# A decoder on one core: the self-attention stage and the last stage become one stage that shares a single extra PSUM bank, and the expert numbers are loaded into registers ahead of the loop

**Trace summary.** One profiled execution on the slowest core, in us unless ns is written; L12 is line 12 of the kernel. 1 busy time (PEld: TensorE's weight loads), 2 busy tenths in 40 slices (PEclk: granted clock), 3 DMA queues, 4 the chain that ended last, 5 costly groups with the idle time before them and its releaser, 6 DMA issues. The chain is left out here.

```text
span 1579.7 us, 22671 instructions
## 1 busy us (share of the span) xinstructions
PE 1216.5 (77%) x7378; PEld 695.5 (44%) x7378; DVE 1068.9 (68%) x2024; ACT 906.2 (57%) x1510; POOL 939.2 (59%) x1011
## 2 busy tenths in 40 slices
PE   4789889889887589999834776289999998456652
PEld 2234434434442335666632776145555554334421
DVE  1699999999989445667642565266767665258862
ACT  3686686687684146555502665046666667256663
POOL 1688998998988303444427245476666661146664
PEclk9699999999999899999967999589999999655555
DMA  4121231231220200000072300100000000100000
GB/s 140 63 94 41 94 108 45 90 103 48 86 94 20 84 16 7 11 10 11 1 219 71 82 26 24 40 11 12 15 16 15 12 9 10 40 14 21 14 14 20
DMA packets 60450, 73.11 MB, mean 46 GB/s; under 512 B 7216, under 2 KB 48880, under 8 KB 59952
## 3 DMA queue, kind: packets, MB, share of 16 engines
q1 hardware_dynamic: 56880, 65.03, 13.0%
q0 software_dynamic: 2304, 4.79, 0.8%
q10 hardware_dynamic: 1152, 1.85, 0.3%
HBM read 57.62 MB, written 14.04 MB: 45 GB/s over the span
## 5 line engine op out<-in xcount | busy, mean ns | idle before, releaser
L656 POOL TENSOR_TENSOR mb_g<-mb_h,mb_crep 128x1024 f32<-128x1024 f32 x128 | 300.4, 2361 | 57.5 <-DVE mb_h L587 48.7
L587 DVE TENSOR_TENSOR_SCAN mb_h<-mb_dA,mb_dBx 128x1024 f32<-128x1024 f32 x128 | 291.5, 2277 | 9.2 <-issue 8.6
L350 PE MATMUL mb_yps<-mb_g,mb_ident 128*128 128x512 f32 x512 | 250.0, 612 | 28.2 <-POOL mb_g L656 28.2
L580 DVE TENSOR_TENSOR mb_dBx<-mb_du,mb_dBx 128x1024 f32<-128x1024 f32 x128 | 155.0, 1211 | 40.9 <-POOL mb_du L688 31.5
L460 ACT ACTIVATE mb_dA<-mb_dl,mb_a_neg 128x510 f32<-128x510 f32 x256 | 166.4, 710 | 24.1 <-DVE mb_h L587 23.9
L2001 DVE TENSOR_REDUCE sa_mx<-sa_mps 128x3 f32<-128x384 f32 x256 | 130.5, 552 | 55.0 <-PE sa_mps L1811 52.6
L1928 ACT ACTIVATE sa_p<-sa_sps 128x384 f32<-128x384 f32 x256 | 112.2, 493 | 94.8 <-PE sa_sps L1827 93.1
L350 PEld LDWEIGHTS mb_yps<-mb_g,mb_ident 128*128 128x128 f32 x512 | 97.4, 194 | 122.7 <-issue 69.7
L1060 POOL TENSOR_TENSOR xa_e<-xa_e,xa_rc 128x1024 f32<-128x1024 f32 x32 | 60.9, 1902 | 135.0 <-DVE xa_rc L1021 135.0
L337 PE MATMUL mb_dBx<-mb_bc,mb_sel 128*128 128x512 bf16 x256 | 79.2, 393 | 11.2 <-DVE mb_h L587 11.0
L1018 DVE TENSOR_REDUCE xa_sm<-xa_e 128x16 f32<-128x1024 f32 x32 | 39.0, 1220 | 63.3 <-ACT xa_e L962 63.3
(11 more groups left out here) (407 smaller groups left out, 2994.2 us busy)
## 6 DMA issues: line engine op xcount, KB each, us to landing
mb_crep<-mb_c_rows SPq DMA_DIRECT2D x64, 512.0 KB, 3.9
ff_w<-ff_w_w SPq DMA_DIRECT2D x2, 2048.0 KB, 10.6
x_sorted<-ff_xs SPq DMA_DIRECT2D x1, 2640.0 KB, 12.6
ff_xs<-x_sorted SPq DMA_DIRECT2D x10, 264.0 KB, 5.1
mb_xt<-x SPq DMA_DIRECT2D x8, 256.0 KB, 4.1
x<-mb_xo SPq DMA_DIRECT2D x8, 256.0 KB, 2.3
xa_xt<-x SPq DMA_DIRECT2D x16, 128.0 KB, 2.1
sa_xt<-x SPq DMA_DIRECT2D x16, 128.0 KB, 2.1
```

Source lines behind the costliest of these rows:

```text
L350: m = pe.matmul(yps[:], ident[:], g[S % R][:, e, :], start=False, stop=(i == Q - 1 and e == 1))
L580: V.tensor_tensor(dBx[S % RP][:], du[j][:].unsqueeze(1).broadcast_to([P, 2, N]), dBx[S % RP][:], ALU.mult).then_inc(dBx_done, 1)
L587: V.tensor_tensor_scan(h[S % R][:].rearrange("p e n -> p (e n)"), dA[S % R][:].rearrange("p e b t -> p (e b t)"), dBx[S % RP][:].rearrange ...
L656: G.tensor_tensor(g[S % R][:], h[S % R][:], crep[:, 2 * i:2 * i + 2, :], ALU.mult).then_inc(g_done, 1)
```

**Old kernel.**

- median of 3 runs: 1588.74 us (1585.91 to 1589.31)
- profiled execution, time and span: 1581.66 us, 1579.7 us
- PE / PEld busy in the span: 1216.5 / 695.5 us
- DVE / ACT / POOL busy in the span: 1068.9 / 906.2 / 939.2 us
- mean granted TensorE clock: 0.878
- switch stage, main loop: from 871.8 us on
- self-attention, first transposes to last store: 1008.1 to 1360.3 us
- last stage, first to last store issued: 1439.1 to 1572.7 us

**Computes.**

```python
# stage mb: Mamba block; stage xa: cross attention to ctx, 16 heads of 64
# stage ff: switch feed-forward, one of 8 experts for each token, F = 512
x3 = layernorm(x2 + p_max * expert(x2))
# stage sa: causal self-attention with rotary positions, 16 heads of 8
q, k, v = rope(x3 @ WQ.T + bq), rope(x3 @ WK.T + bk), x3 @ WV.T + bv
x4 = layernorm(x3 + softmax(q @ k.T / sqrt(8), causal) @ v @ Wo.T + bo)
# last stage (tl): cross attention to ctx with one head of 128, then a quantised gated feed-forward
x5 = layernorm(x4 + softmax((ln(x4) @ Wq + bq) @ (ln(ctx) @ Wk + bk).T * 128**-0.5) @ (ln(ctx) @ Wv + bv) @ Wo + bo)
s  = 127 / max|x5|                       # for each token
xq = clip(round(x5 * s), -128, 127) / s
h  = silu(xq @ wq(w_gate).T) * (xq @ wq(w_up).T)     # wq: weights rounded to -1, 0, 1 times their mean
out = layernorm(x5 + act_quant(h) @ wq(w_down).T)
```

**Patch.** The last stage as a stage of its own is gone. `joint_stage` is the self-attention stage with 208 steps (before 176), and from step 52 on each tail unit of two sequences starts every 16 steps (`PERIOD`); `due(i, c, at)` gives the unit whose step number `at` falls on this step. Each step carries at most a few pieces of the tail. All tail matmuls write one bank `tb`, in a fixed order (`turns`), and each waits until the reader of the use before has emptied it. To make room for `tb` the maxima have two banks instead of three. The attention's result goes to SBUF (`x4`) and no longer through DRAM. A gate piece is half a tile (256 columns of gate and of up in one bank), with silu written as `g/2 * (1 + tanh(g/2))`: one tanh on ScalarE and two operations on VectorE. Rounded values are transposed in f32 and the rounding constant is taken off at the eviction, so that the GpSimd pass over the hidden values (`hq`) is gone. The tail's tiles are single where they had two to four buffers. In the switch stage the 40 expert numbers are loaded into registers before the loop: on PE and ACT 20 before the `Ahead` work and 20 after it, on DVE all 40 before `vector_keys`. Scratch tiles of `Ahead` now belong to the switch stage.

```diff
 class Ahead:    # only vo, wt, wmean, kk, c0 live on; the other tiles move to scratch(), held by the switch stage
...
@@ switch_stage, tensor (scalar alike) @@
+            pe.wait_ge(own, at("expert"))
+            expert_of = [pe.value_load(expert[0:1, n:n + 1], min_val=0, max_val=E - 1) for n in range(SLOTS // 2)]
             ahead.tensor(pe, ident, xps)
             pe.wait_ge(f_ld, 16 * len(experts))
-            pe.wait_ge(own, at("expert"))
+            expert_of += [pe.value_load(expert[0:1, n:n + 1], min_val=0, max_val=E - 1) for n in range(SLOTS // 2, SLOTS)]
...
             def outward(u):
-                ex = [pe.value_load(expert[0:1, 2 * u + t:2 * u + t + 1], min_val=0, max_val=E - 1) for t in range(2)]
...
@@ switch_stage, vector @@
+            expert_of = [dve.value_load(expert[0:1, n:n + 1], min_val=0, max_val=E - 1) for n in range(SLOTS)]
+
             ahead.vector_keys(dve, xps)
...
-def attn_stage(nc, x_in, x_out, w):
+def joint_stage(nc, x_in, x_out, w, wl, ready):
...
-    MR, XR, XBR, VR, KR = 3, 3, 6, 5, 3
+    MR, XR, XBR, VR, KR = 2, 3, 6, 5, 3
+    UB, F, ROUND, S = 2, ready.F, ready.ROUND, ready.S
...
+    TT, TU, FH = UB * NT, U // UB, F // 2
+    BASE, PERIOD = 8 * 6 + 4, 16
...
+        tb = s.ps("tb", [P, 512])
...
-        STEPS = [(i, c) for i in range(-2, U + 4) for c in range(PAIRS)]
+        STEPS = [(i, c) for i in range(-2, U + 8) for c in range(PAIRS)]
+        GATES = (11, 12, 13, 14, 15, 18, 19, 20)
+        MID = {5: ("weights", 0), 23: ("hidden", 0), 24: ("hidden", 2)}
+        END = {0: ("tokens", 0), 1: ("scores", 0), 5: ("values", 0), 10: ("rounded", 0), 23: ("hidden", 1),
+               24: ("hidden", 3), 25: ("down", 0), **{at: ("gate", n) for n, at in enumerate(GATES)}}
+        per_unit = {"gate": len(GATES), "hidden": TT}
+        emptied_by = {"tokens": yT_ev, "scores": scaled, "weights": eT_ev, "values": r5_done, "rounded": xqT_ev,
+                      "gate": h_done, "hidden": hT_ev, "down": r7_done}
+        def due(i, c, at):
+            u, rest = divmod(PAIRS * (i + 2) + c - BASE - at, PERIOD)
+            return [u] if rest == 0 and 0 <= u < TU else []
+        turns = [(u, name, n) for i, c in STEPS for where in (MID, END) for at, (name, n) in where.items()
+                 for u in due(i, c, at)]
+        def tail_bank(pe, u, name, n):
+            at = turns.index((u, name, n))
+            if at > 0:
+                v, last, k = turns[at - 1]
+                pe.wait_ge(emptied_by[last], v * per_unit.get(last, 1) + k + 1)
...
@@ tensor @@
-                ahead(pe, max_done, NH * u + 2 * a - 1)
+                ahead(pe, max_done, NH * u + 2 * a + 2 - MR)
...
+            def gate_up(u, n):
+                tail_bank(pe, u, "gate", n)
+                t, half = divmod(n, 2)
+                pe.wait_ge(xqT_ev, u + 1)
+                for k in range(2):
+                    m = pe.matmul(tb[:, k * FH:(k + 1) * FH], xqT[:, t * P:(t + 1) * P],
+                                  wt[:, k, half * FH:(half + 1) * FH], start=True, stop=True)
+                m.then_inc(gu_mm, 1)
+            def turn_hidden(u, t):
+                tail_bank(pe, u, "hidden", t)
+                pe.wait_ge(hr_done, TT * u + t + 1)
+                for k in range(FC):
+                    m = pe.transpose(tb[:, k * P:(k + 1) * P], hh[:, t, k * P:(k + 1) * P], ident[:])
+                m.then_inc(hT_mm, 1)
...
             for i, c in STEPS:
                 if on(i):
                     maxima(i, c)
                 us, a = scored(i, c)
                 if on(us):
                     scores(us, a)
+                for u in due(i, c, 5):
+                    turn_weights(u)
+                for u in due(i, c, 23):
+                    turn_hidden(u, 0)
...
+                for n, at in enumerate(GATES):
+                    for u in due(i, c, at):
+                        gate_up(u, n)
...
@@ scalar @@
+            def gate(u, n):
+                m = u * per_unit["gate"] + n
+                sc.wait_ge(gu_mm, m + 1)
+                ahead(sc, h_done, m - 1)
+                A(gt[m % 2][:], tb[:, 0:FH], ACT.Tanh, scale=gu[:, n // 2, 0:1]).then_inc(g_done, 1)
+            def take_hidden(u, t):
+                sc.wait_ge(hT_mm, TT * u + t + 1)
+                ahead(sc, down_mm, u)
+                A(hqT[:, t, :], tb[:], ACT.Identity, bias=neg_round[:, 0:1]).then_inc(hT_ev, 1)
...
@@ vector @@
+            def gated(u, n):
+                t, half = divmod(n, 2)
+                m = u * per_unit["gate"] + n
+                dve.wait_ge(g_done, m + 1)
+                then(V.scalar_tensor_tensor(gg[:], gt[m % 2][:], 1.0, tb[:, 0:FH], ALU.add, ALU.mult))
+                if half == 0:
+                    ahead(dve, hT_mm, TT * (u - 1) + t + 1)
+                V.scalar_tensor_tensor(hh[:, t, half * FH:(half + 1) * FH], tb[:, FH:F], gs[:, t:t + 1], gg[:], ALU.mult,
+                                       ALU.mult).then_inc(h_done, 1)
...
             for i, c in STEPS:
                 if c == 0 and on(i - 1):
                     negate(i - 1)
                 if on(i):
                     top_of(i, 2 * c), top_of(i, 2 * c + 1)
...
                 if c in (4, 5) and on(i - 2):
                     divide(i - 2, c - 4)
...
+                for n, at in enumerate(GATES):
+                    for u in due(i, c, at + 1):
+                        gated(u, n)
+                for u in due(i, c, 26):
+                    residual7(u)
...
-def tail_stage(nc, x_in, x_out, w, ahead):
...
```

More of the change, by code:

```diff
@@ L1709, in attn_stage @@
         shift = s.sb("shift", [P, NT])
-        xo = s.sb("xo", [P, NT, D])
+        bo_l = s.sb("bo_l", [P, D])
+        neg_round = s.sb("neg_round", [P, 1])
+        rounder = s.sb("rounder", [P, 1])
+        hw = s.sb("hw", [P, 2])
+        x4 = [s.sb(f"x4{k}", [P, TT, D]) for k in range(2)]
+        yb = s.sb("yb", [P, TT, D])
+        yT = s.sb("yT", [P, N])
+        istats = s.sb("istats", [P, TT, 6])
+        imv = s.sb("imv", [P, TT, 2])
+        irstd = s.sb("irstd", [P, TT])
+        e = s.sb("e", [P, TT, S])
+        emx = s.sb("emx", [P, TT])
+        esm = s.sb("esm", [P, TT])
+        erc = s.sb("erc", [P, TT])
+        eT = s.sb("eT", [S, N])
+        r5 = s.sb("r5", [P, TT, D])
+        stats5 = s.sb("stats5", [P, TT, 6])
+        mv5 = s.sb("mv5", [P, TT, 2])
+        rstd5 = s.sb("rstd5", [P, TT])
+        shift5 = s.sb("shift5", [P, TT])
+        x5 = [s.sb(f"x5{k}", [P, TT, D]) for k in range(2)]
+        am = s.sb("am", [P, TT])
+        scx = s.sb("scx", [P, TT])
+        gu = s.sb("gu", [P, TT, 2])
+        gs = s.sb("gs", [P, TT])
+        xr = s.sb("xr", [P, TT, D])
+        xqT = s.sb("xqT", [P, N], BF16)
+        gt = [s.sb(f"gt{k}", [P, FH]) for k in range(2)]
+        gg = s.sb("gg", [P, FH])
+        hh = s.sb("hh", [P, TT, F])
+        ham = s.sb("ham", [P, TT])
+        hsc = s.sb("hsc", [P, TT])
+        hs = s.sb("hs", [P, TT])
+        hqT = s.sb("hqT", [P, TT, F], BF16)
+        r7 = s.sb("r7", [P, TT, D])
+        stats7 = s.sb("stats7", [P, TT, 6])
+        mv7 = s.sb("mv7", [P, TT, 2])
+        rstd7 = s.sb("rstd7", [P, TT])
+        shift7 = s.sb("shift7", [P, TT])
+        xo = s.sb("xo", [P, TT, D])
         mps = [s.ps(f"mps{k}", [P, 512]) for k in range(MR)]
@@ L1771, in _ @@
             for i, c in STEPS:
-                if c == 4 and on(i - 3):
-                    sp.wait_ge(xo_done, i - 2)
-                    sp.dma_start(x_out[i - 3], xo[:]).then_inc(st, 16)
+                for u in due(i, c, 28):
+                    sp.wait_ge(out_done, u + 1)
+                    sp.dma_start(x_out[u], xo[:]).then_inc(st, 16)
                 if c == 7 and on(i + 2 + XR) and on(i + 2):
@@ L1891, in project_out, with turn_tokens, context_scores @@
                 m.then_inc(out_mm, 1)
+            def turn_tokens(u):
+                tail_bank(pe, u, "tokens", 0)
+                pe.wait_ge(xo_done, UB * u + UB)
+                for t in range(TT):
+                    m = pe.transpose(tb[:, t * P:(t + 1) * P], x4[u % 2][:, t, :], ident[:])
+                m.then_inc(yT_mm, 1)
+            def context_scores(u):
+                tail_bank(pe, u, "scores", 0)
+                pe.wait_ge(yT_ev, u + 1)
+                for t in range(TT):
+                    keys = (UB * u + t // NT) * S
+                    m = pe.matmul(tb[:, t * S:(t + 1) * S], yT[:, t * P:(t + 1) * P], kk[:, keys:keys + S],
+                                  start=True, stop=True)
+                m.then_inc(t_mm, 1)
@@ new lines, in turn_weights, with context_values @@
+            def turn_weights(u):
+                tail_bank(pe, u, "weights", 0)
+                pe.wait_ge(norm_done, u + 1)
+                for t in range(TT):
+                    m = pe.transpose(tb[0:S, t * P:(t + 1) * P], e[:, t, :], ident[:])
+                m.then_inc(eT_mm, 1)
+            def context_values(u):
+                tail_bank(pe, u, "values", 0)
```

(255 more changed lines are left out.)

579 lines of the change are left out of this document (74 added, 505 removed).

**Estimate beforehand.** TensorE was taken to bound full attention, latency the last stage. Attention 351 + tail 57 + gate waits 45 + other waits 20 + drain 50 + start 9 = 532, against 580: 48 us less, switch loop 5 less; 1535 us, range 1495 to 1580.

**Outcome.** The edit cost 4.4% of the run time.

The changed kernel takes 1653.99 us (1649.02 to 1665.25, 4 runs) against 1587.33 us: ratio 1.0439, 95% interval 1.0401 to 1.0477. The forecast was 1535 us, range 1495 to 1580, and faster with a chance of 0.84. It went the other way by 67 us.

The account below looks back on a forecast made before the run.

Parts of the forecast that it names:

- the bank's round trip: Joint stage, tail bank: a gate step takes 3.1 us instead of 2.3, 0.7 charged for each of 64, 45 us.
- the bad case: Joint stage, strongest rival: round trip takes 4 us a gate step, TensorE idles, 1605 us; chance of slower 0.13.
- all waits of the tail: Joint stage: 45 us for gate steps plus 20 for other turns of the bank and the lost maxima bank.
- the tail's TensorE work: Joint stage: tail matmuls and f32 transposes an estimated 65 us at full clock, 57 of them beside attention.
- the lost maxima bank and the other turns: Joint stage: other turns of the tail bank and the maxima bank given up cost 20 us.
- the drain: End of the joint stage: the last tail unit starts only when attention is over, about 50 us.
- TensorE as the bound in full attention: Self-attention before the change: TensorE is the full engine, 39.2 of 40 us busy at full clock.
- The switch stage: Switch loop: removing register loads gains some 14 us, loading them ahead delays its start by about 9, leaving 5.
- The way to the other side: Joint stage, strongest rival: 4 us a gate step, other pieces stall too, TensorE idles, 1605 us; chance of slower 0.13.

**Why the prediction was wrong.**

**The main cause.** The tail's matmuls share one PSUM bank, and the kernel got slower because VectorE empties that bank at the very end of its step, behind attention work that it could have done later. With the gating (two operations that read the bank, and the maximum over their result) moved to the front of VectorE's step, and nothing else touched, the time went from 1654.0 to 1589.5 us: 64.5 of the 66.7 us of the loss. The trace of the changed kernel has TensorE waiting 94.7 us for the second of these operations, which itself takes 0.48 us; the tanh that they need from ScalarE was late in only 17 of 64 cases. The next maxima stand behind the gate piece in TensorE's list, so that they come late as well: VectorE waited 75.7 us for them, and 20.6 with the gating first. In the two traces the stretch with the tail is 64 us shorter; 43 of them are idle time of TensorE and 21 are busy time, at a granted clock of 0.86 over the stretch against 0.89 with the gating first. The Trainium skill, page "PSUM — Partial Sum Buffer", section "Engine vs sequencer instructions", says that the queues of ScalarE, VectorE and GpSimd are strict FIFO. The trace agrees: in one step the tanh is done at 1195.43 us and its reader starts at 1199.47, with VectorE busy on other things between.

**The step that failed: the bank's round trip.** A gate step is a step in which TensorE also makes one gate piece in the tail's bank. The prediction put two maxima of 0.55 us and then two gating operations before TensorE may refill the bank: 3.1 us for a gate step, and 0.7 us of wait for each of 64, 45 us in all. It counted none of the other calls that stand ahead of the gating on VectorE's list: by turn, five operations that split the maxima, key copies, a division, two bias additions, a residual and layer norms. Several of them wait for matmuls of TensorE (19.4 us for keys, 13.7 for projections, 16.8 for the attention's output). In the changed kernel the five gate steps in a row of one unit took (1330.03 - 1302.84) / 5 = 5.4 us each, and the three behind them about (1351.24 - 1337.72) / 3 = 4.5; the prediction's own figure for the bad case was 4. In the stretch with the tail TensorE is idle for 116 us, where the prediction had priced 65 for all waits of the tail. With the gating put right behind the maxima, which is the order that the prediction priced, the kernel took 1604.9 us and the five gate steps (1312.23 - 1291.60) / 5 = 4.1 us each, still 1 us over its 3.1. So 49 us of the loss belonged to what follows the maxima, which the prediction left out, and 15 to the maxima and their splitting. The two figures of the prediction don't fit each other either: 3.1 in place of 2.3 is 0.8 us, and 0.4 of it are the gate piece's own matmuls (1194.53 to 1194.92 us in the step of the changed kernel's trace), which it also counts with the tail's TensorE work, so that 0.4 and not 0.7 was left to charge. That error went the other way and hid a part of the first.

**What the repaired order still lacks.** 1589 us is not 1535, but the 54 us between them are mostly not the round trip. With the gating first TensorE is idle for 73 us of the 392 with the tail beside attention, where full attention in the kernel before left it idle for 2% (0.8 of 40 us), 8 us in such a stretch: some 65 us more, about what the prediction gave for the waits (45 for the gate steps, 20 for the lost maxima bank and the other turns). That the sizes agree is in part luck, since the order is another one and so are the waits: 41.7 us are waits for the maxima, which VectorE does after the gating. Taken alone, in the kernel before, two banks for the maxima instead of three cost 8.4 us. That a third bank would give the 41.7 us back was not tried.

What is missing is work and the end of the stage. The matmuls that write the tail's bank, with the gating first, beside attention and behind it (columns without GpSimd, which doesn't touch the bank):

```profile
1120.00:1512.00 392.00, 80.02 (x493) 52.31 (x494) 65.03 (x165) 54.37 (x98) 0.89 0.03 8
1512.00:1585.00 73.00, 25.90 (x113) 15.28 (x111) 13.75 (x35) 12.51 (x22) 0.50 0.03 8
```

They keep TensorE busy for 80 us beside attention, where the prediction had 57 at full clock: 23 us too little. With 23 us in the drain that is 46 of the 54 us; the other 8 are not accounted for.

**The drain.** The last tail unit can start only when attention is over. Predicted 50 us from its start to the end; measured 72.7 us (1578.9 to 1651.6) in the changed kernel and 72.5 with the gating first. It is one unit alone, with TensorE busy for 26 of 73 us, at a granted clock of 0.50, the lower of the two levels in the trace. This term was too small by 23 us.

**TensorE as the bound in full attention.** Right for the kernel before (39.2 of 40 us). But a full engine in the profile before is no promise for a stage with new waits: it was busy 340 of 456 us in the changed kernel. Nor did its work come out as forecast: attention kept it busy for 316 us before (1008 to 1352 us), with the forecast's 65 for the tail that is 381, and with the gating first it is busy 434 us from 1010 to 1585, 107 of them on the tail.

**The last stage's table loads.** The prediction has no term for them. Before, the last stage switched 13 times between exp and silu, at 1.28 us each; in the changed kernel ScalarE loads one table in the whole joint stage. The Trainium skill, page "ScalarE: Activation LUTs", section "Table sets: the hidden batching unit", lists tanh in the set of exp, and the trace agrees: 64 tanh and 256 exp with one load. What the 12 loads less are worth in the time was not measured.

**The switch stage.** Net 5 us predicted, 2.7 us measured with this part alone (interval from 9 us faster to no change). The expert numbers are loaded ahead of the loop, which was to save 14 us in it and cost 9 ahead of it. Both halves were sized too small: in the changed kernel the loop got 23 us shorter (105.1 to 82.1 us from first to last bias addition), and it began 21 us later once the first stage's 7 us are taken off. On VectorE the 40 loads cost about the same wherever they stand: 24.6 us of issue in the loop, 25.9 in one block. On TensorE more of them shows ahead of the loop: 21.0 and 15.3 us of issue in two blocks of 20, where the loop had 13.2 us in front of the matmuls that use them. Ahead of the loop VectorE loads its 40 before it makes the keys, and TensorE, behind its own first block, then waits another 17.3 us for the keys.

**The way to the other side** was named rightly: the prediction's strongest rival was a round trip of 4 us with TensorE idle and 1605 us, and it gave slower a chance of 0.13. The mechanism is the one that came. With the gating right behind the maxima both figures of the rival were met, 4.1 us and 1604.9 us; the time in part by luck, since the tail's work and the drain were 46 us short as well. In the changed kernel, with the gating last, the gate steps took about 1 us more than that. The chance was too low, because the calls between the maxima and the gating stood in no sum.

**What to carry to other kernels.**

When a second pipeline is woven into a stage whose engine is full, through one shared bank, look first at where the operation that gives the bank back stands in its engine's step; here its place, last or first, was worth 64.5 of 1654 us. To price such a weave, write out the whole list of the releasing engine between the matmuls and the release, with the waits in it, and not its busy share: here 1 us of gating behind up to 4 us of unrelated work made gate steps of 4.5 to 5.4 us. Moving scalar loads out of a loop pays only as far as they land in idle time; here 105 us became 82, and 21 of the 23 were given back ahead of the loop.

**What was not expected of the hardware.**

TensorE's waits came with a lower granted clock, which added to their price. In full attention it was 1.00 with TensorE 98% busy. In the changed kernel it was 0.86 over 456 us at 75% busy, with stretches at 0.79; with the gating first it was 0.89 over 392 us at 81% busy. The trace has two levels only, 1.00 and 0.50, so that by these means roughly 130 us were at the lower one in the changed kernel and 90 with the gating first. The same matmuls took 340 us in the one and 319 in the other: about a third of the 64 us between the two (21) is busy time that went with the lower clock, and not wait. That the waits brought the clock down is not shown apart from this.

Loading one expert number into a register took VectorE 0.62 to 0.65 us (24.6 us for 40 in the loop, 25.9 in one block). For TensorE it was 0.77 and 1.05 us (15.3 and 21.0 us for 20 in the two blocks), other waits that the profile doesn't show perhaps included.
